# Routed experts on one core: rows scattered behind their token, products copied by ACT

**Trace summary.** The page is one execution under the profiler, slowest core; times in us unless marked ns, Lnnn a source line. Parts: engine busy times, 40 slices in busy tenths (PEclk is TensorE's granted clock), DMA queues, the critical chain, the costliest instruction groups (busy, mean ns, idle before and its releaser), DMA issues.

```text
span 875.9 us, 17949 instructions
## 1 busy us (share of the span) xinstructions
PE 651.0 (74%) x4273; PEld 510.6 (58%) x4273; DVE 569.0 (65%) x1369; ACT 388.9 (44%) x815; POOL 430.6 (49%) x590
## 2 busy tenths in 40 slices
PE   3977977977977435689999988888887787784330
PEld 2545454565555313578888878888787684453120
DVE  2455645645735559687778777778775679954544
ACT  2345355355355229466656666566564552000000
POOL 3132432333333018666666555564664534777774
PEclk9978978977986855699999999999999999986865
DMA  7062262063064023289999999998999983333332
GB/s 252 7 113 76 73 106 40 29 130 57 0 139 78 16 65 108 88 266 280 283 292 287 290 279 281 279 279 279 280 261 234 233 240 103 102 111 114 108 113 79
DMA packets 91225, 141.19 MB, mean 161 GB/s; under 512 B 15320, under 2 KB 64184, under 8 KB 90688
## 3 DMA queue, kind: packets, MB, share of 16 engines
q1 hardware_dynamic: 55360, 85.30, 34.7%
q0 software_dynamic: 12800, 34.62, 15.8%
q10 hardware_dynamic: 23040, 20.98, 7.3%
HBM read 103.06 MB, written 25.20 MB: 146 GB/s over the span
## 4 chain that ended last, share of the span: by engine, by line
SPq 25%; issue 19%; PE 18%; POOL 17%; DMA 11%; DVE 5%; ACT 4%; POOLq 1%; ACTq 0%; DVEq 0%
POOL yg L1592 10%; SPq L374 9%; SPq L516 7%; DMA w2b<-w_t 4%; SPq L520 4%; SPq L524 4%; PE PS L592 3%; POOL xg L1570 3%; DMA xg<-h_rows,ti 3%; PE PS L409 2%; PE PS L607 2%; PE PS L608 2%; POOL hot_s L1556 2%; DMA k_stack<-k_hi 1%; POOL ti L1579 1%
## 5 line engine op out<-in xcount | busy, mean ns | idle before, releaser
L1570 POOL DMA_INDIRECT xg<-h_rows,ti x156 | 162.4, 1041 | 130.1 <-POOL ti L1579 104.1
L807 PE MATMUL PS<-xgT,w1b 128*88 128x128 f32 x1280 | 173.7, 280 | 33.0 <-DMA w1b<-w_t 29.9
L807 PEld LDWEIGHTS PS<-xgT,w1b 128*88 128x88 f32 x1280 | 147.4, 160 | 51.5 <-issue 42.7
L1047 ACT ACTIVATE w_hi<-w2b 88x512 fp32r<-88x512 f32 x160 | 100.9, 631 | 127.9 <-DMA w2b<-w_t 121.9
L1401 DVE TENSOR_TENSOR w_lo<-w2b,w_hi 88x512 fp32r<-88x512 f32 x160 | 110.4, 690 | 72.2 <-ACT w_hi L1047 70.3
L1592 POOL DMA_INDIRECT yg<-expert_rows,ki x96 | 94.7, 987 | 37.3 <-issue 24.4
L819 PE MATMUL PS<-w_hi,hx_hi 88*128 88x256 f32 x320 | 104.1, 325 | 0.1
L1533 POOL TENSOR_SCALAR_AFFINE_SELECT s<-s 128x512 f32<-128x512 f32 x64 | 48.6, 760 | 89.7 <-ACT s L979 89.6
L1276 DVE TENSOR_TENSOR s<-s 128x768 f32<-128x768 f32 x64 | 49.3, 773 | 66.3 <-POOL s L1533 64.7
L819 PE MATMUL PS<-w_hi,hx_lo 88*128 88x256 f32 x320 | 91.0, 284 | 0.0
L819 PE MATMUL PS<-w_lo,hx_hi 88*128 88x256 f32 x320 | 90.6, 283 | 0.0
(11 more groups left out here) (176 smaller groups left out, 1100.3 us busy)
## 6 DMA issues: line engine op xcount, KB each, us to landing
w1b<-w_t SPq DMA_DIRECT2D x160, 176.0 KB
w2b<-w_t SPq DMA_DIRECT2D x160, 176.0 KB
expert_rows<-yb ACTq DMA_DIRECT2D x160, 128.0 KB
k_stack<-k_hi SPq DMA_DIRECT2D x64, 64.0 KB, 2.4
mod_row<-modulation_rows SPq DMA_DIRECT2D x4, 1024.0 KB, 5.1
q_stack<-q_hi SPq DMA_DIRECT2D x56, 64.0 KB, 2.3
xg<-h_rows,ti POOLq DMA_INDIRECT x156
q_stack<-q_lo SPq DMA_DIRECT2D x32, 64.0 KB, 2.4
```

Of the source, the lines that this page charges most:

```text
L807: last = mm(PS[0:IP, 4 + b, i * P:(i + 1) * P], w1b[:, slot, c, i * IP:(i + 1) * IP], xgT[:, b, c, :], start=(c == 0), stop=(c == EC - 1))
L1047: a(w2_hi[:, slot, :, :], w2b[:, slot, :, :], ACT.Identity).then_inc(s_w2h, 1)
L1570: g.indirect_dma_start(out=xg[:, slot, :], out_offset=None, in_=h2_dram, in_offset=bass.IndirectOffsetOnAxis(ap=index, axis=0)).then_inc(s ...
```

**Starting point.**

| | us |
|---|---|
| time, median of 3 runs (881.21 to 883.47) | 882.61 |
| the profiled execution's own time | 877.64 |
| its span | 875.9 |
| busy in it: TensorE / VectorE / ScalarE / GpSimd | 651.0 / 569.0 / 388.9 / 430.6 |
| first gather of the experts' tiles begins at | 357.68 |
| first gather of the last stage begins at | 732.41 |
| share of the span by the chain that ended last: GpSimd / DMA / TensorE | 17% / 11% / 18% |

**Task.**

```python
x = hidden_states.reshape(-1, 256)                       # 2048 tokens
probs = softmax(x @ gate_w.T)                            # 64 experts
topk_w, topk_idx = top_k(probs, 6)
topk_w = topk_w / sum(topk_w)
combine = sum(one_hot(topk_idx, 64) * topk_w[..., None], axis=1)
h = silu(einsum('th,eih->tei', x, experts_w1))           # inner width 176
y = einsum('tei,ehi->teh', h, experts_w2)
routed_out = einsum('teh,te->th', y, combine)
g, u = split(x @ shared_gate_up.T, 2)                    # 352 each
shared_out = silu(g) * u @ shared_down.T
out = x_res + gb * (routed_out + shared_out)
```

**Patch.** Each tile's rows are scattered by an indirect DMA of GpSimd to the place 6 x token + choice; slots that hold no token have a place out of bounds and are skipped. So GpSimd issues two indirect DMAs per tile, in a program without loops, and reads its indices from `tok_of` and `dest_of` directly, with no copy between. To know the choice, the one-hot products of the six choices go to six PSUM banks, not one, and VectorE works out token and place from them. ScalarE copies the outer product from PSUM in place of VectorE. The rings of gathered rows and weights have eight slots. The weights `wk` are computed between VectorE's work on the first tiles. In the last stage SyncE reads the six rows of each token as one run, one plain DMA per token tile; gate and residual go to GpSimd and the store of the output to ScalarE's queue; `acc` has four buffers.

```diff
-RING = 4
+RING = 8
+PARTS = 4
 SLOT_TILES = -(-ROUTED_TILES // RING) * RING
...
-        y_dram = nc.dram_tensor("expert_rows", [SLOT_TILES * P, E], F32, kind="Internal").ap()
+        y_dram = nc.dram_tensor("choice_rows", [TOK * TOPK, E], F32, kind="Internal").ap()
...
-        ti = late("ti", [P, RING], U32)
+        hit = yg[:, 2, :, 0:SLOT_TILES]
+        tok1, hit_sum, no_row, dest = (yg[:, 3, k, 0:SLOT_TILES] for k in range(4))
         xg = late("xg", [P, RING, E])
         xgT = late("xgT", [P, 2, EC, P])
         w1b = late("w1b", [P, RING, EC, INNER])
         w2b = late("w2b", [IP, RING, IC, E])
         hx = late("hx", [IP, 2, IC, P])
-        hx_hi = late("hx_hi", [IP, RING, IC, P], F32R)
-        hx_lo = late("hx_lo", [IP, RING, IC, P], F32R)
-        w2_hi = late("w2_hi", [IP, RING, IC, E], F32R)
-        w2_lo = late("w2_lo", [IP, RING, IC, E], F32R)
-        yb = late("yb", [P, RING, E])
-        ki = late("ki", [P, TPG, TOPK], U32)
-        acc = late("acc", [P, 2, E])
+        hx_hi = late("hx_hi", [IP, PARTS, IC, P], F32R)
+        hx_lo = late("hx_lo", [IP, PARTS, IC, P], F32R)
+        w2_hi = late("w2_hi", [IP, PARTS, IC, E], F32R)
+        w2_lo = late("w2_lo", [IP, PARTS, IC, E], F32R)
+        yb = late("yb", [P, PARTS, E])
+        acc = late("acc", [P, TPG, E])
...
-            with sp.Fori(0, TILES // 2) as r:
-                for b in range(2):
-                    then(sp, s_final, 2 * r + b + 1)
-                    sp.dma_start(out[bass.ds((2 * r + b) * P, P), :], acc[:, b, :]).then_inc(s_out[b], 16)
-            for b in range(2):
-                sp.wait_ge(s_out[b], 16 * (TILES // 2))
+            for part in range(PARTS):
+                sp.wait_ge(s_yd[part], 16 * (SLOT_TILES // PARTS))
+            for i in range(TILES):
+                if i >= TPG:
+                    sp.wait_ge(s_acc, i - TPG + 1)
+                sp.dma_start(yg[:, i % TPG, :, :].rearrange("p k f -> p (k f)"),
+                             y_dram[i * P * TOPK:(i + 1) * P * TOPK, :].rearrange("(p k) f -> p (k f)", k=TOPK))\
+                    .then_inc(s_yg[i % TPG], 16)
...
-                    last = mm(PS[:, 3, 0:SLOT_TILES], hot_s[:, b, k, :], hot_g[:, b, k, :],
-                              start=(first and k == 0), stop=(final and k == TOPK - 1))
+                    last = mm(PS[:, 2 + k, 0:SLOT_TILES], hot_s[:, b, k, :], hot_g[:, b, k, :],
+                              start=first, stop=final)
...
-            def store(tile, slot):
-                act.wait_ge(s_yb, tile + 1)
-                act.dma_start(y_dram[bass.ds(tile * P, P), :], yb[:, slot, :]).then_inc(s_yd[slot], 16)
+                a(hx_hi[:, part, :, :], hx[:, b, :, :], ACT.Identity).then_inc(s_hxh, 1)
+            def copy_y(tile, fours, part, first=False):
+                b = part % 2
+                act.wait_ge(s_m2, tile + 1)
+                if not first:
+                    act.wait_ge(s_yd[part], 16 * fours)
+                a(yb[:, part, :], PS[:, 6 + b, 0:E], ACT.Copy).then_inc(s_yb, 1)
+            def three_before(r, q):
+                return RING * q + r - 3, RING // PARTS * q + (r - 3) // PARTS, (r - 3) % PARTS
             for g in range(RING):
                 highs(g, 0, g, first=g < 2)
-            store(0, 0)
+                if g >= 3:
+                    copy_y(*three_before(g, 0), g < 3 + PARTS)
...
+            def store(i):
+                act.wait_ge(s_final, i + 1)
+                act.dma_start(out[i * P:(i + 1) * P, :], acc[:, i % TPG, :]).then_inc(s_out[i % TPG], 16)
...
-            v.tensor_copy(tok_of[:, :], PS[:, 3, 0:SLOT_TILES]).then_inc(s_tok, 1)
+            of_choice = PS[:, 2:2 + TOPK, 0:SLOT_TILES]
+            link(v.tensor_reduce(tok1, of_choice.rearrange("p k g -> p g k"), AX_X, ALU.add))
+            v.tensor_scalar(tok_of[:, :], tok1, -1.0, 0.0, ALU.add, ALU.max).then_inc(s_tok, 1)
+            v.scalar_tensor_tensor(out=hit, in0=of_choice, scalar=0.0,
+                                   in1=C("choice").unsqueeze(2).broadcast_to([P, TOPK, SLOT_TILES]),
+                                   op0=ALU.is_gt, op1=ALU.mult).then_inc(s_hit, 1)
+            v.tensor_scalar(no_row, tok1, 0.0, float(2 ** 20), ALU.is_equal, ALU.mult)
+            dve.wait_ge(s_hit, 1)
+            link(v.tensor_reduce(hit_sum, hit.rearrange("p k g -> p g k"), AX_X, ALU.add))
+            link(v.scalar_tensor_tensor(out=dest, in0=tok1, scalar=float(TOPK), in1=hit_sum,
+                                        op0=ALU.mult, op1=ALU.add))
+            v.tensor_tensor(dest_of[:, :], dest, no_row, ALU.add).then_inc(s_dest, 1)
...
-            def copy_y(tile, rnd, slot, first=False):
-                b = slot % 2
-                dve.wait_ge(s_m2, tile + 1)
-                if not first:
-                    dve.wait_ge(s_yd[slot], 16 * rnd)
-                v.tensor_copy(yb[:, slot, :], PS[:, 6 + b, 0:E]).then_inc(s_yb, 1)
...
+            def lows(tile, slot):
+                part = slot % PARTS
                 dve.wait_ge(s_w2h, tile + 1)
-                v.tensor_tensor(w2_lo[:, slot, :, :], w2b[:, slot, :, :], w2_hi[:, slot, :, :].bitcast(F32), ALU.subtract)
-                if between is not None:
-                    copy_y(*between)
+                v.tensor_tensor(w2_lo[:, part, :, :], w2b[:, slot, :, :], w2_hi[:, part, :, :].bitcast(F32), ALU.subtract)
                 dve.wait_ge(s_hxh, tile + 1)
-                v.tensor_tensor(hx_lo[:, slot, :, :], hx[:, slot % 2, :, :], hx_hi[:, slot, :, :].bitcast(F32),
+                v.tensor_tensor(hx_lo[:, part, :, :], hx[:, slot % 2, :, :], hx_hi[:, part, :, :].bitcast(F32),
                                 ALU.subtract).then_inc(s_parts, 1)
+            SHARES = 4 + 3 * TOPK
+            AHEAD = 3 * RING + 2
             copy_x(0, 0, first=True)
-            for g in range(RING + 2):
+            for g in range(AHEAD):
                 copy_x(g + 1, (g + 1) % RING, first=g == 0)
-                lows(g, g % RING, (g - 2, 0, g - 2, True) if g >= 2 else None)
-                if g >= 3:
+                lows(g, g % RING)
+                if 3 <= g < 2 + SHARES:
                     dve.wait_ge(s_share, g - 2)
-                if g >= 2:
+                if 2 <= g < 2 + SHARES:
                     share(g - 1)
...
-            for slot in range(RING):
-                gather(tok_of[:, slot:slot + 1], slot)
-            with pool.Fori(1, SLOT_TILES // RING) as r:
-                for slot in range(RING):
-                    tile = RING * r + slot
-                    then(pool, s_xt, tile - RING + 1)
-                    g.tensor_copy(ti[:, slot:slot + 1], tok_of[:, bass.ds(tile, 1)]).then_inc(s_ti, 1)
-                    then(pool, s_ti, tile - RING + 1)
-                    gather(ti[:, slot:slot + 1], slot)
-            pool.wait_ge(s_ystored, 1)
-            pool.wait_ge(s_slots, 1)
-            idx = slot_i[:, :].bitcast(U32)
-            def choices(i, b):
-                g.tensor_copy(ki[:, b, :], idx[:, bass.ds(8 * i, TOPK)]).then_inc(s_ki, 1)
-                then(pool, s_ki, i + 1)
-                for k in range(TOPK):
-                    g.indirect_dma_start(out=yg[:, b, k, :], out_offset=None, in_=y_dram,
-                                         in_offset=bass.IndirectOffsetOnAxis(ap=ki[:, b, k:k + 1], axis=0))\
-                        .then_inc(s_yg[b], 16)
-            for t in range(TPG):
-                choices(t, t)
-            with pool.Fori(1, TURNS) as j:
-                for t in range(TPG):
-                    i = TPG * j + t
-                    then(pool, s_acc, i - TPG + 1)
-                    choices(i, t)
+            def scatter(tile):
+                pool.wait_ge(s_yb, tile + 1)
+                g.indirect_dma_start(out=y_dram, out_offset=bass.IndirectOffsetOnAxis(ap=dest_of[:, tile:tile + 1], axis=0),
+                                     in_=yb[:, tile % PARTS, :], in_offset=None, bounds_check=TOK * TOPK - 1,
+                                     oob_is_err=False).then_inc(s_yd[tile % PARTS], 16)
+            for tile in range(RING):
+                gather(tok_of[:, tile:tile + 1], tile)
+            pool.wait_ge(s_dest, 1)
+            for tile in range(SLOT_TILES):
+                scatter(tile)
+                if tile + RING < SLOT_TILES:
+                    pool.wait_ge(s_xt, tile + 1)
+                    gather(tok_of[:, tile + RING:tile + RING + 1], tile % RING)
+            pool.wait_ge(s_ws, 16 * 4)
+            for i in range(TILES):
+                pool.wait_ge(s_acc, i + 1)
+                g.tensor_tensor(acc[:, i % TPG, :], acc[:, i % TPG, :], gate_row[:, i // 2, :], ALU.mult).then_inc(s_gate2, 1)
+                pool.wait_ge(s_gate2, i + 1)
+                g.tensor_tensor(acc[:, i % TPG, :], acc[:, i % TPG, :], x_all[:, i * E:(i + 1) * E], ALU.add)\
+                    .then_inc(s_final, 1)
```

(146 more changed lines are left out.)

1 line of the change is left out of this document (removed).

**Outcome.** The kernel now needs 1.8% more time.

The changed kernel takes 900.11 us, the median of 4 runs (894.42 to 905.64), against 883.04 us for the kernel before (881.21 to 884.25). The ratio is 1.0185, with a 95% interval of 1.0134 to 1.0236: it is slower by 1.9%. The profiled span grew from 875.9 to 903.9 us.

What follows compares the result with a forecast made beforehand. The prediction took GpSimd's queue to bound the tiles and VectorE the last stage: first gather at 359 us, 410 for 320 indirect DMAs, 4 for landing and load, 80 for the last stage, 7 from span to time: 860 us, range 828 to 898.

Steps and rivals of the forecast that it cites:

- first gather: Start of the experts' tiles: the first gather was taken to begin near 359 us.
- 320 indirect DMAs: Experts' tiles: GpSimd issues 320 for 160 tiles, 397 to 426 us, taken as 410, ending at 769 us.
- from the last scatter to the end: End of the kernel: a landing and a first load of 4 us, then a last stage of 80.
- span: Whole kernel: tiles ending at 769 us, then 4 and 80 us, giving a span of 853 us.
- 7 below it was forecast: Whole kernel: 7 us added to the span of 853 for the difference between span and time, giving 860.
- The 1.33: Experts' tiles: upper price in us of one indirect DMA, 1.03 plus 0.3 as for gathers there before.
- the 1.24: Experts' tiles: lower price in us of one indirect DMA, taken from the 96 gathers of the old last stage.
- nothing comes on top of that price: Experts' tiles: index-copy waits vanish, skipped rows spare DMA engines, ScalarE has room, so none of these should add time.
- ScalarE has room for the copy of the outer products: Experts' tiles: a copy of 0.42 us fits on ScalarE beside its idle 124.6 us.
- the skipped rows: Experts' tiles: rows skipped by the scatters spare the DMA engines, which were 0.92 busy; no separate size given.
- The last stage: After the tiles: VectorE sets it instead of GpSimd's gathers, near 80 us where 144 were, 64 less.
- The strongest way to the other side: Experts' tiles: scatters dearer or waiting, 1.45 us mean for all 320, about 914 us; slower overall given 0.20.

**Why the prediction was wrong.**

The main cause of the slower time is GpSimd's in-order queue among the experts' tiles: every tile now needs two indirect DMAs from it, and each holds it for about 1.08 us and 0.3 us of issue, whatever it moves. Before, a tile took 2.3 us and GpSimd was busy for little over half of them; now it takes 2.8, and GpSimd fills them. With the scatters left out and plain stores in their place the kernel took 833.2 us, where the kernel before took 890.73 on the same chip (its rows are then not in order of choice, so it is no kernel to use); with scatters added to that which move no row at all it took 908.7, in the same ratio to the kernel before (1.018) as the changed kernel (1.0185). The tiles took 375.4, 454.6 and, in the changed kernel, 447.8 us.

| us | forecast | measured |
|---|---|---|
| first gather | 359 | 365.4 |
| 320 indirect DMAs | 410 | 451.3 |
| from the last scatter to the end | 84 | 87.2 |
| span | 853 | 903.9 |
| time | 860 | 900.11 |

The profiled execution's span lies 3.8 us above the median time, where 7 below it was forecast; that made the miss 40 us and not 51, and it was luck. An execution's own time was 1.7 us over its span in both profiles (877.64 and 875.9, 905.64 and 903.9); the rest of the 7 came from a profiled execution before that was a short one.

- The mechanism was foreseen: 320 indirect DMAs in one queue set how long the tiles take. Its size was not. The prediction took 1.28 us for each, between 1.24 (the last stage's gathers of the kernel before) and 1.33 (the 1.03 of its gathers among the tiles, plus 0.3); it was 451.3 / 320 = 1.41. This term alone is 41 of the 51 us that the span was off, and turned a gain into a loss.
- Where the 41 us come from: at their medians the 320 would have taken 160 x (0.98 + 1.02) + 320 x 0.3 = 416 us, 6 over the forecast. Single ones that took longer add 27 us, and waits beyond 0.3 us add the rest, some 8; the first scatter alone waited 4.71 us for the first outer product.
- The 27 us have a pattern that the prediction did not look for: they are all on the 115 indirect DMAs that began while an operation of VectorE with two inputs in SBUF was already under way; the other 205 took their usual time. In the kernel before, 57 of the 160 gathers among the tiles began so, and they carry 10.6 of the 10.9 us by which the gathers were too long. The 1.33 had this in it, at 0.07 us each; the 1.24, from a stage where the subtractions for the low parts do not run, was low for a place among the tiles. Here it is 27 / 320 = 0.09 us each; the rest of the way to 1.41 is mostly the scatter's 1.02 in place of 0.98 (0.02) and the waits (0.03).
- The prediction held that nothing comes on top of that price; this was wrong. It moved the eighteen operations for the weights in among the tiles as if they were free there. With them put back behind the tiles the kernel took 897.41 us, a ratio of 1.0065, the tiles 8.9 us less and the last stage 2.8 more: beside such an operation an indirect DMA took 2.14 us where 1.02 is usual. VectorE had the time, GpSimd had not. The Trainium skill (SBUF — State Buffer, Who interferes with whom) has a VectorE instruction with two inputs in SBUF contend with a GpSimd instruction that reads SBUF. The traces agree if an indirect DMA counts as one that reads SBUF, which no run shows. The same section infers that a `tensor_tensor` does not hold up the making of descriptors; here two indirect DMAs beside one took 2.14 and 2.36 us, none of the 320 took over 1.52 us with those operations moved away, and the measurement decides.
- That ScalarE has room for the copy of the outer products was right: it took 0.36 us, and with VectorE copying instead the ratio to the kernel before was 1.0139 (1.0048 to 1.0231), not told apart from 1.0185.
- That the skipped rows (slots that hold no token) spare the transfers was right and worth nothing, behind a queue that was slower than they are. The DMA share fell from 0.92 to 0.70 in the stretch from 500 to 560 us, but most of that is the slower pace: by it alone the share would be 0.92 x 2.32 / 2.80 = 0.76, an estimate.
- The last stage was nearly right. It shrank by 56.4 us where 64 were forecast, and from the last scatter to the end it took 87.2 where 84 were. Of what it lacks, 80 x (0.552 - 0.488) = 5.1 us are weighted sums on VectorE: of all 96, the 24 that began while GpSimd ran its gate or residual took 0.70 us on the mean, the other 72 took 0.48. The change itself put that work there.
- The first gather came 7.7 us later than before, not 1.3. One reduction of 1.16 us over six PSUM banks has come in ahead of it. In four variants of the changed kernel, with the same code before that point, it began at 361.3 to 365.5 us, so part of this differs from run to run; the rest is open.
- The strongest way to the other side was named nearly rightly: a scatter that is dearer or waits, at 1.45 us for the mean of all and 914 us in all. The price and the outcome are near what was measured (1.41 and 900.11); the reason is not, for a scatter's mean was the gather's, 1.08 us, and the waits were small. It was given too small a chance, since the margin was never worked out. By the forecast's own numbers the span stays the same if the tiles end 64 us later than at 728, that is (792 - 359) / 320 = 1.35 us for each indirect DMA, where 1.28 was taken and 1.33 called possible. With the measured gain of 56.4 us and the start 7.7 later, it is some (371.2 + 56.4 - 7.7) / 320 = 1.31.

**What to carry to other kernels.**

Count what an in-order queue must issue per tile, and price each item with its gap: here an indirect DMA costs GpSimd 1.3 to 1.4 us even if it moves nothing, so a scatter per tile is only free where a tile takes over 2.8 us for other reasons. Take that price from a stage with the same work beside it: among the tiles over a third of them began while VectorE ran an operation with two inputs in SBUF, and only these took longer. Before moving work from a stage that ends last into one that is said to have room, work out the price per item at which the move breaks even; if it lies inside your own range for the price, the sign of the result is open. In this kernel, the last stage's plain reads are worth their 56 us only if the rows reach their order at a lower price than a second item per tile in that queue.

**What the runs showed of the hardware.**

- A scatter by indirect DMA, 128 rows of 1 KB, costs GpSimd the same whether it moves its rows or none: 1.02 us for the usual one; over all 160, 1.08 us on the mean in the changed kernel and 1.09 in the variant that skipped every row.
- An indirect DMA that meets a VectorE `tensor_tensor` of 1.21 us with two inputs in SBUF can take 1.1 to 1.4 us longer (2.14 us where 1.02 is usual, 2.36 where 0.98 is). Not each one does. Beside the six one-input reductions for the weights, of 1.21 us as well, every indirect DMA took 0.97 to 1.02 us.
- What counts in these traces is what is under way when the indirect DMA begins. In the changed kernel all seven that took over 0.6 us too long began beside a VectorE operation with two inputs in SBUF, and of the 205 that did not begin so none was over 0.12 us too long, though such an operation often began during one. The shorter subtraction for `w_lo` (0.68 us) made 80 of them 0.20 us longer on the mean, up to 0.51. Only the variant in which VectorE copies the outer products has exceptions, 4 of 196.
- It works the other way as well. In the last stage of the changed kernel, a weighted sum that starts while GpSimd runs its gate or residual took 0.70 us on the mean of 24, up to 0.87, where the other 72 took 0.48 (the chain that ended last, in order of time: start, length, what):

```profile
840.51 0.50 DVE acc L1477
...
896.74 0.67 DVE acc L1477
897.43 0.84 DVE acc L1477
```

Beside them, in the timeline:

```profile
896.39 0.72 POOL L1587 TENSOR_TENSOR acc<-acc,gate_row 128x256 f32<-128x256 f32 x1 [1.92 <-DVE acc L1477]
896.74 3.08 DVE L1477 SCALAR_TENSOR_TENSOR acc<-yg,wk,acc 128x256 f32<-128x256 f32 x5
897.19 0.79 POOL L1589 TENSOR_TENSOR acc<-acc,x_all 128x256 f32<-128x256 f32 x1
```
